# A decoder layer on one core: rotation sums and first rests of q and k on GpSimd, moves part by part, up product per token half

## The diff under test

The sum that ends a rotation (`rot`) and the first remainder (`rest`) become steps of GpSimd. All three parts of q and k of every batch are moved as soon as each is there (for batches 2 and 3 one step moved all three before). One slot buffer in HBM is cleared and used by the three batches in turn; there were three. x is loaded and gets its bias per batch. The up product, its relu and the wait of the down product go by halves of 128 tokens. The orders of all engines are new; TensorE projects batches 0, 1 and most of 2 ahead of the first `max`.

```diff
 ORDER = {
     "tensor": (
-        ("project", 0, 0), ("project", 0, 1), ("project", 0, 2), ("rank", 0, 0), ("project", 0, 3),
-        ("project", 1, 0), ("project", 1, 1), ("project", 1, 2), ("slots", 0, 0), ("project", 1, 3), ("max", 0, 0),
-        ("max", 0, 1), ("max", 0, 2), ("max", 0, 3), ("max", 0, 4), ("project", 2, 0), ("project", 2, 1),
+        ("project", 0, 0), ("rank", 0, 0), ("project", 0, 1), ("project", 0, 2), ("project", 0, 3),
+        ("project", 1, 0), ("project", 1, 1), ("project", 1, 2), ("project", 1, 3), ("project", 2, 0),
+        ("project", 2, 1), ("project", 2, 2), ("max", 0, 0), ("max", 0, 1), ("max", 0, 2), ("max", 0, 3),
...
     "vector": (
-        ("plan", 0, 0), ("rope", 0, 0), ("rope", 0, 1), ("rope", 0, 2), ("rest", 0, 0), ("rest", 0, 1),
-        ("rest", 0, 2), ("plan", 0, 1), ("value", 0, 0), ("rope", 1, 0), ("rope", 1, 1), ("reduce", 0, 0),
+        ("plan", 0, 0), ("rope", 0, 0), ("plan", 0, 1), ("rope", 0, 1), ("rope", 0, 2), ("value", 0, 0),
+        ("rope", 1, 0), ("rope", 1, 1), ("rope", 1, 2), ("rope", 2, 0), ("rope", 2, 1), ("value", 1, 0),
+        ("reduce", 0, 0), ("reduce", 0, 1), ("reduce", 0, 2), ("reduce", 0, 3), ("reduce", 0, 4), ("reduce", 0, 5),
...
     "gpsimd": (
-        ("clear", 0, 0), ("low", 0, 0), ("low", 0, 1), ("low", 0, 2), ("low", 1, 0), ("low", 1, 1), ("low", 1, 2),
+        ("clear", 0, 0), ("rot", 0, 0), ("rest", 0, 0), ("low", 0, 0), ("rot", 0, 1), ("rot", 0, 2),
+        ("rest", 0, 1), ("rest", 0, 2), ("rot", 1, 0), ("low", 0, 1), ("low", 0, 2), ("rot", 1, 1), ("rot", 1, 2),
...
+        ("causal", 0, 11), ("power1", 0, 0), ("power1", 0, 1), ("spread", 0, 0), ("spread", 0, 1), ("rot", 3, 0),
+        ("rot", 3, 1), ("causal", 1, 0), ("causal", 1, 2), ("rot", 3, 2), ("rest", 3, 0), ("rest", 3, 1),
+        ("rest", 3, 2), ("causal", 1, 3), ("causal", 1, 5), ("causal", 1, 6), ("low", 3, 0), ("low", 3, 1),
...
-                elif name == "move":
-                    sp.wait_ge(s["parts_done"], 3 * b + (i or NQB) + 1)
-
+                elif name in ("move_high", "move_mid", "move"):
+                    part = ("move_high", "move_mid", "move").index(name)
+                    sp.wait_ge(s[("hi_part", "mid_part", "parts_done")[part]], 3 * b + (i or NQB) + 1)
                     if b >= 2:
                         sp.wait_ge(s["score_mm"], UNITS * G * (b - 1) - (UNITS * G // 2 if i == 1 else 0))
-                    parts_move(sp, b, i or 1, (2,) if b < 2 else (0, 1, 2))
+                    parts_move(sp, b, i or 1, (part,))
...
@@ step "up" on TensorE @@
-                    for t in range(NT):
-                        wait_shared(pe, ("x2t", b, t))
+                    wait_shared(pe, ("x2t", b, i))
                     for m in range(ND):
                         cols = slice(m * P, (m + 1) * P)
-                        last = fp32(pe, ps[:, m * S:(m + 1) * S], [w_up[:, k, cols] for k in range(ND)],
-                                    [x2t[:, k, :] for k in range(ND)])
+                        last = fp32(pe, ps[:, cols], [w_up[:, k, cols] for k in range(ND)],
+                                    [x2t[:, k, i * P:(i + 1) * P] for k in range(ND)])
...
@@ step "rope" on VectorE @@
-                    dve.tensor_tensor(qk_rot[rows, i, :], rc[rows, n % 2, :], rs[rows, n % 2, :],
-                                      ALU.add).then_inc(s["rot_done"], 1)
...
+                elif name == "rot":
+                    pool.wait_ge(s["rope_cos"], n + 1)
...
+                    pool.tensor_tensor(qk_rot[rows, i, :], rc[rows, n % 2, :], rs[rows, n % 2, :],
+                                       ALU.add).then_inc(s["rot_done"], 1)
+                elif name == "rest":
+                    pool.wait_ge(s["hi_part"], 3 * b + i + 1)
...
+                    pool.tensor_tensor(qk_rest[rows, i, :], qk_rot[rows, i, :], qk_parts[rows, c, 0, i, :],
+                                      ALU.subtract).then_inc(s["rest_done"], 1)
                 elif name == "spread":
...
-                    pool.wait_ge(s["zeroed"], 16 * BY_DMA)
-                    pool.indirect_dma_start(in_slots[b], bass.IndirectOffsetOnAxis(ap=slot_at[:, i, b:b + 1], axis=0),
+                    if b:
+                        pool.wait_ge(sorted_in[(b - 1) % 2], 32 * ((b - 1) // 2 + 1))
+                    else:
+                        pool.wait_ge(s["zeroed"], 16)
+                    pool.indirect_dma_start(in_slots, bass.IndirectOffsetOnAxis(ap=slot_at[:, i, b:b + 1], axis=0),
```

More of the change, by code:

```diff
@@ L81 @@
     "sync": (
[L82 to L91, removed]
@@ L97 @@
-        ("store", 0, 1), ("store", 1, 0), ("store", 1, 1), ("store", 2, 0), ("store", 2, 1), ("store", 3, 0),
-        ("store", 3, 1),
+        ("load_x", 0, 0), ("load_x", 1, 0), ("zero", 0, 0), ("fetch", 2, 0), ("move_high", 0, 1),
+        ("move_mid", 0, 1), ("move", 0, 1), ("move", 0, 2), ("fetch", 3, 0), ("move_mid", 0, 2),
+        ("move_high", 0, 2), ("move_high", 1, 0), ("move_mid", 1, 0), ("move", 1, 0), ("fetch_ex", 0, 0),
+        ("move_max", 0, 0), ("load_x", 2, 0), ("fetch_ex", 0, 1), ("fetch_ex", 0, 2), ("fetch_ex", 0, 3),
@@ new lines @@
+        ("fetch_ex", 0, 4), ("fetch_ex", 0, 5), ("fetch_ex", 0, 6), ("fetch_ex", 0, 7), ("load_o", 0, 0),
+        ("fetch_ex", 0, 8), ("fetch_ex", 0, 9), ("move_mid", 2, 0), ("move", 2, 0), ("move_max", 1, 0),
+        ("move_high", 2, 0), ("fetch_ex", 0, 10), ("fetch_ex", 1, 0), ("fetch_ex", 1, 1), ("fetch_ex", 1, 2),
+        ("fetch_ex", 1, 3), ("sort_in", 0, 0), ("move_high", 3, 0), ("move_mid", 3, 0), ("move", 3, 0),
+        ("load_x", 3, 0), ("move_max", 2, 0), ("fetch_ex", 1, 4), ("fetch_ex", 1, 5), ("fetch_ex", 1, 6),
@@ new lines @@
+        ("fetch_ex", 1, 7), ("fetch_ex", 1, 8), ("load_ffn", 0, 0), ("fetch_ex", 1, 9), ("fetch_ex", 1, 10),
+        ("sort_out", 0, 0), ("sort_out", 0, 1), ("fetch_ex", 2, 0), ("fetch_ex", 2, 1), ("fetch_ex", 2, 2),
+        ("move_max", 3, 0), ("fetch_ex", 2, 3), ("fetch_ex", 2, 4), ("fetch_ex", 2, 5), ("fetch_ex", 2, 6),
+        ("fetch_ex", 2, 7), ("sort_in", 1, 0), ("fetch_ex", 2, 8), ("fetch_ex", 2, 9), ("fetch_ex", 2, 10),
+        ("sort_in", 2, 0), ("sort_out", 1, 0), ("sort_out", 1, 1), ("store", 0, 0), ("fetch_ex", 3, 0),
@@ L99 @@
+        ("fetch_ex", 3, 1), ("fetch_ex", 3, 2), ("fetch_ex", 3, 3), ("fetch_ex", 3, 4), ("fetch_ex", 3, 5),
+        ("fetch_ex", 3, 6), ("sort_out", 2, 0), ("sort_out", 2, 1), ("fetch_ex", 3, 7), ("fetch_ex", 3, 8),
+        ("fetch_ex", 3, 9), ("fetch_ex", 3, 10), ("store", 0, 1), ("store", 1, 0), ("store", 1, 1),
+        ("store", 2, 0), ("store", 2, 1), ("store", 3, 0), ("store", 3, 1),
     ),
     "tensor": (
-        ("project", 0, 0), ("project", 0, 1), ("project", 0, 2), ("rank", 0, 0), ("project", 0, 3),
@@ new lines @@
+        ("max", 1, 5), ("probs", 0, 4), ("probs", 0, 5), ("max", 1, 6), ("probs", 0, 6), ("max", 1, 7),
+        ("probs", 0, 7), ("probs", 0, 8), ("max", 1, 8), ("probs", 0, 9), ("max", 1, 9), ("probs", 0, 10),
+        ("probs", 0, 11), ("max", 1, 10), ("max", 1, 11), ("pv", 0, 0), ("pv", 0, 1), ("maxrow", 1, 0),
+        ("heads", 0, 0), ("heads", 0, 1), ("attnt", 0, 0), ("attnt", 0, 1), ("wo", 0, 0), ("wo", 0, 1),
+        ("probs", 1, 0), ("probs", 1, 1), ("project", 2, 3), ("probs", 1, 2), ("project", 3, 0), ("project", 3, 1),
@@ new lines @@
+        ("probs", 1, 3), ("probs", 1, 4), ("max", 2, 0), ("max", 2, 1), ("probs", 1, 5), ("project", 3, 2),
+        ("probs", 1, 6), ("probs", 1, 7), ("max", 2, 2), ("max", 2, 3), ("probs", 1, 8), ("probs", 1, 9),
+        ("max", 2, 4), ("probs", 1, 10), ("probs", 1, 11), ("max", 2, 5), ("max", 2, 6), ("max", 2, 7),
+        ("gather", 0, 0), ("max", 2, 8), ("max", 2, 9), ("gather", 0, 1), ("max", 2, 10), ("max", 2, 11),
+        ("expert", 0, 0), ("maxrow", 2, 0), ("expert", 0, 1), ("pv", 1, 0), ("pv", 1, 1), ("max", 3, 0),
@@ new lines @@
+        ("max", 3, 1), ("probs", 2, 0), ("probs", 2, 1), ("heads", 1, 0), ("max", 3, 2), ("probs", 2, 2),
+        ("hidt", 0, 0), ("max", 3, 3), ("probs", 2, 3), ("probs", 2, 4), ("hidt", 0, 1), ("max", 3, 4),
+        ("max", 3, 5), ("probs", 2, 5), ("heads", 1, 1), ("probs", 2, 6), ("max", 3, 6), ("max", 3, 7),
+        ("probs", 2, 7), ("probs", 2, 8), ("down", 0, 0), ("down", 0, 1), ("probs", 2, 9), ("max", 3, 8),
+        ("max", 3, 9), ("probs", 2, 10), ("attnt", 1, 0), ("probs", 2, 11), ("attnt", 1, 1), ("max", 3, 10),
@@ new lines @@
+        ("max", 3, 11), ("wo", 1, 0), ("wo", 1, 1), ("maxrow", 3, 0), ("pv", 2, 0), ("pv", 2, 1), ("heads", 2, 0),
+        ("probs", 3, 0), ("probs", 3, 1), ("heads", 2, 1), ("attnt", 2, 0), ("probs", 3, 2), ("probs", 3, 3),
+        ("project", 3, 3), ("attnt", 2, 1), ("probs", 3, 4), ("probs", 3, 5), ("wo", 2, 0), ("x2t", 0, 0),
+        ("probs", 3, 6), ("wo", 2, 1), ("x2t", 0, 1), ("probs", 3, 7), ("gate", 0, 0), ("gate", 0, 1),
+        ("up", 0, 0), ("gather", 1, 0), ("probs", 3, 8), ("gather", 1, 1), ("probs", 3, 9), ("up", 0, 1),
@@ new lines @@
```

(151 more changed lines are left out.)

109 lines of the change are left out of this document (13 added, 96 removed), and 24 rows, old and new, of the table ORDER.

## The program it belongs to

```python
# 1: attention, 16 query heads, 4 key/value heads, head width 16, fp32
q, k = rope(x @ Wq + bq), rope(x @ Wk + bk)          # q*cos + rotate_half(q)*sin
w = softmax(where(causal, q @ k.T / 4, -1e9))
stage = (w @ (x @ Wv + bv)) @ Wo + bo
# 2: one of 4 experts per token, chosen by the token's id
stage = (silu(x @ C[e].T) * (x @ C[e].T)) @ C[e].T   # C = ctx, one matrix for all three
# 3: dense part, and an expert part scaled by the sum of two softmax weights
stage = relu(x @ Wup.T) @ Wdn.T + sum(softmax(top2(x @ Wgate.T))) * (x @ Wexpert)
```

## Baseline

| | |
|---|---|
| time, median of 3 runs | 173.99 us (173.3 to 178.7) |
| the profiled execution | 172.99 us, span 170.9 us |
| TensorE matmul busy | 143.6 us (84%) |
| VectorE busy | 116.9 us (68%) |
| ScalarE busy | 70.5 us (41%) |
| GpSimd busy | 70.8 us (41%) |
| mean granted TensorE clock | 0.934 |

### One profiled run, no edit

The page is one execution under the profiler, slowest core; times in us unless marked ns, Lnnn a source line. Parts: engine busy times, 40 slices in busy tenths (PEclk is TensorE's granted clock), DMA queues, the critical chain, the costliest instruction groups (busy, mean ns, idle before and its releaser), DMA issues.

```text
span 170.9 us, 3354 instructions
## 1 busy us (share of the span) xinstructions
PE 143.6 (84%) x1026; PEld 90.1 (53%) x1026; DVE 116.9 (68%) x302; ACT 70.5 (41%) x162; POOL 70.8 (41%) x119
## 2 busy tenths in 40 slices
PE   6829968488798779977799999899997999999960
PEld 2527735144253464653664535563864666586840
DVE  1399899959998898975343705876459328668783
ACT  3013113012885954324255738965234545324220
POOL 8004013011659967924422442795436240532303
PEclk9985899759999999999759999999999999999997
DMA  4934488857906997199750879708597041000011
GB/s 124 270 115 111 113 187 184 157 201 205 329 31 147 130 349 242 62 202 174 254 146 2 250 202 321 245 7 264 149 290 262 29 151 33 4 31 31 0 61 61
DMA packets 22672, 26.16 MB, mean 153 GB/s; under 512 B 3200, under 2 KB 16128, under 8 KB 22656
## 3 DMA queue, kind: packets, MB, share of 16 engines
q1 hardware_dynamic: 20160, 23.60, 50.5%
q0 software_dynamic: 576, 1.57, 2.8%
q10 hardware_dynamic: 1920, 0.79, 2.2%
HBM read 17.99 MB, written 4.00 MB: 129 GB/s over the span
## 4 chain that ended last, share of the span: by engine, by line
PE 23%; issue 19%; POOL 11%; DVE 7%; DMA 6%; SPq 2%; ACT 1%; POOLq 1%; DVEq 0%
PE shared L408 6%; POOL rstd L1126 6%; PE shared L595 3%; PE sc_ps L584 3%; DMA q_st<-qk_parts 3%; POOL veps L1121 3%; PE max_ps L555 2%; PE shared L371 2%; DMA x_slots<-in_slots 2%; SPq L388 2%; DMA in_slots<-x,slot_at 1%; DVE stats L858 1%; POOL y_tok L1155 1%; PE max_ps L546 1%; DVE x L867 1%
## 5 line engine op out<-in xcount | busy, mean ns | idle before, releaser
L1001 DVE TENSOR_REDUCE mx<-max_ps 128x2 f32<-128x512 f32 (+1 forms) x48 | 31.4, 685 | 11.7 <-PE max_ps L555 11.3
L738 ACT ACTIVATE probs<-sc_ps 128x512 f32<-128x512 f32 x48 | 26.9, 597 | 14.3 <-PE sc_ps L584 14.2
L1163 POOL TENSOR_SCALAR_AFFINE_SELECT probs<-probs 128x512 f32<-128x512 f32 x32 | 20.6, 660 | 25.8 <-ACT probs L738 25.7
L408 PE MATMUL shared<-w_ex,xg 128*32 128x256 f32 x352 | 22.7, 381 | 0.2 <-ACT xg L821 0.2
L555 PE MATMUL max_ps<-k_st,q_st 96*128 96x128 bf16 (+1 forms) x128 | 20.6, 270 | 0.0
L1143 POOL TENSOR_TENSOR qk_parts<-qk_rest,qk_parts 128x256 bf16<-128x256 f32 (+1 forms) x12 | 8.1, 684 | 27.8 <-ACT qk_parts L759 27.8
L584 PE MATMUL sc_ps<-q_st,k_st 97*128 97x512 bf16 x48 | 17.8, 407 | 0.9 <-ACT probs L738 0.7
L1121 POOL TENSOR_SCALAR veps<-mv 128x1 f32<-128x1 f32 x24 | 6.2, 257 | 28.9 <-DVE mv L862 28.6
L408 PEld LDWEIGHTS shared<-w_ex,xg 128*32 128x32 f32 x352 | 11.7, 109 | 10.4 <-issue 3.4
L371 PE MATMUL shared<-xt,w_qk 128*128 128x256 f32 x48 | 14.7, 447 | 1.4 <-DMA w_qk<-in_w_qk 0.7
L555 PEld LDWEIGHTS max_ps<-k_st,q_st 96*128 96x128 bf16 x128 | 12.4, 107 | 4.5 <-issue 1.4
(11 more groups left out here) (103 smaller groups left out, 251.7 us busy)
## 6 DMA issues: line engine op xcount, KB each, us to landing
w_ex<-in_w_ex SPq DMA_DIRECT2D x44, 256.0 KB, 3.5
q_st<-qk_parts SPq DMA_DIRECT2D x18, 128.0 KB, 4.6
in_slots<-probs SPq DMA_DIRECT2D x3, 352.0 KB, 4.4
xt<-in_x_t SPq DMA_DIRECT2D x4, 256.0 KB, 4.0
x_bo<-in_x SPq DMA_DIRECT2D x1, 1024.0 KB, 6.2
out<-y_out SPq DMA_DIRECT2D x8, 128.0 KB, 1.7
k_st<-qk_parts ACTq DMA_DIRECT2D x24, 32.0 KB, 3.7
q_st<-qk_parts SPq DMA_DIRECT2D x12, 64.0 KB, 2.5
```

Source lines behind the costliest of these rows:

```text
L408: last = pe.matmul(ps[TS * t:TS * (t + 1), n * D:(n + 1) * D], lhs[:, k, TS * j:TS * (j + 1)], w_ex[:, (NTILE * b + j) % RING, k, :], star ...
L738: act.activation(probs[:, i, :], sc_ps[n % 2][:, :], ACT.Exp, scale=SCALE)\
L1001: dve.tensor_reduce(mx[:, c, int(u > 0), h:h + nh, g // 2], max_ps[n % 2][:, :].rearrange("p (h k) -> p h k", h=nh), AX.X, ALU.max).then_i ...
L1163: pool.affine_select(out=block_p, in_=block_p, compare_op=ALU.is_ge, fill=0.0, base=0, pattern=[[0, R], [1, P]], channel_multiplier=-1)\
```

## Forecast, written ahead of the run

The prediction took VectorE to bound the kernel up to about 60 us and TensorE afterwards. From 174 us it took 8 us gained and added 2 us for the halved up product: 168 us, range 161 to 174.5.

## Timing with the edit

Change in run time: -6.9%.

| | before | after |
|---|---|---|
| time, median of 4 runs | 174.13 us (173.3 to 178.7) | 162.06 us (161.06 to 163.65) |
| ratio after / before | | 0.9306, interval 0.9224 to 0.9389 |
| span of the profiled execution | 170.9 us | 161.2 us |
| VectorE busy | 116.9 us | 106.0 us |
| GpSimd busy | 70.8 us | 84.6 us |

What follows compares the result with a forecast made beforehand.

Steps and rivals of the forecast that it cites:

- VectorE as the bound: VectorE limits the kernel up to about 60 us; moving 12 rotation sums and 12 first rests frees 11.4 us there.
- the 24 steps: The 12 sums and 12 first rests on GpSimd, priced at 684 ns each, 16.4 us; most should fit.
- 8 us gained from that and from the moves: Gain counted from 11.4 us of VectorE work and 3.4 us of TensorE's wait for moves of q.
- The moves' wait of 3.4 us: TensorE's wait for moves of q, taken away by moving part by part and by batch 2's earlier rotation.
- 2 us lost by the halved up product: On TensorE, 64 matmuls of 128 columns take 9.6 us for 7.8 us, about 2 us more.
- The way to the other side: Batch 3's six added GpSimd steps (4.1 us) delay masks and products with v, ending at 178 us; slower by over 2%: 0.11.

## Review

### Why the prediction was right, and which terms were wrong

The forecast was 168 us with 161 to 174.5, faster; measured were 162.06 us, 0.9306 of before.

**The main cause.** The rotation sums no longer stand in VectorE's list ahead of the row maxima, in an order that is laid out for it. With only the 12 sums put back on VectorE, everything else as after, the kernel took 173.61 us (ratio to before 0.9993, 0.9941 to 1.0045): the gain is gone. The first maximum then came 8.0 us later and TensorE waited 13.3 us for maxima instead of 4.1 us. It takes both halves, the move and the order. The old order with sums and rests on GpSimd took 179.41 us: TensorE's longest wait there, 7.83 us, was for ScalarE's exponentials, which stood behind a sum that came late from GpSimd. The new order with all sums and rests on VectorE took 178.85 us, or 172.33 us with the rests placed so that VectorE rarely waits for ScalarE. The runs say nothing of other orders.

**VectorE as the bound, 11.4 us of sums and rests taken from it: right.** Its busy time fell by 10.9 us and GpSimd paid 16.5 us for the 24 steps, forecast 16.4 us. But the gain is the sums': with the sums on VectorE the kernel took 173.61 us with the rests on GpSimd and 172.33 us with the rests well placed on VectorE. What the rests are worth with the sums on GpSimd was not tried.

**8 us gained from that and from the moves, out of 11.4 + 3.4 us: right in size, wrong in its parts, and so in part luck.** With the up product made whole again the kernel took 165.83 us, 7.3 us under the kernel before measured beside it (173.15 us). But the share was taken by judgement, and the new order had no term of its own. The moves' wait of 3.4 us, which was to go, is 2.8 us after. What moving the parts one by one is worth stays open: the new order with sums and rests on VectorE took 188.35 us with a single move for each of the last two batches and the up product whole, 178.85 us without these two, and TensorE's wait for the parts of k was 4.0 and 0.7 us. A sum was priced on VectorE at its mean; what it costs there depends on GpSimd: the eight ahead of the first maximum took 7.9 us with the rests on GpSimd, 3.4 us would be their undisturbed time.

**2 us lost by the halved up product: the step that failed.** I counted only TensorE's busy time, and that too high: 64 matmuls of 128 columns took 8.4 us instead of 7.8 us, not 9.6 us. What was left out is the waiting: the down product of 128 tokens needs the relu of these 128 only, and the first half fills time in which TensorE would stand for something else. With the up product whole the kernel took 165.83 us, 3.8 us more than after, and TensorE had 3.9 us of waits that the kernel after has not: 1.6 us for the relu and 2.3 us at three other steps. In the traces 3.0 us of the lag grow from the first up product on; the rest was there before it. This holds in the new order; in the kernel before, TensorE stood only 0.2 us for the relu. A loss of 2 us where 3.8 us were gained is 5.8 us, about the whole distance between 168 and 162.06 us. The measured parts do not simply add up, though: 11.5 us for the sums and 3.8 us for the halves are more than the 12 us of the whole.

**The way to the other side, GpSimd's added steps pushing masks and products with v back, to 178 us: the push came, the price did not.** GpSimd's last mask of batch 1 ended at 71.0 us, before at 65.3 us. The product of batch 1 started 5.8 us later than before (71.4 against 65.6 us), but TensorE was busy for 8.56 and 9.02 us of the two stretches of 10 us around it, with maxima of batch 2 and experts of batch 0, which the new order puts there. In the old order the same move of work cost 6.3 us (179.41 against 173.15 us), through ScalarE.

### What to carry to other kernels

An instruction moved off a loaded engine is worth what stands behind it in that engine's in-order list, not its own time: 12 sums of 0.42 us undisturbed, 5.0 us in all, cost 11.5 us when they were put back. Such a move has to come with a new order: here the move in the old order made the kernel slower (179.41 against 173.15 us), and the new order without the move gained nothing (172.33 us at its best, ratio 0.9954). And when a product is halved, look at what TensorE would wait for around it before counting the additional matmuls.
